# Attention and expert kernel: three PSUM work banks shared by a plan, other engine orders, PE kept busy at both ends, the last chain on VectorE

### Which function is being tuned?

```python
# x: (16, 4, 375) float32
def tok(x):                               # nine dilated causal conv blocks on 4 channels
    for i in range(9):
        h = relu(conv1d(x, conv_w[i], dilation=2 ** i, causal) + conv_b[i])
        x = x + batchnorm(h)
    return transpose(out_w @ x + out_b)   # (16, 375, 64)

def attn(x):                              # 8 heads of 32; q, k, v of layernorm(x), gate of x
    q, k, v = heads(layernorm(x) @ W_qkv.T)
    gate = sigmoid(x @ W_gate.T + b_gate)
    a = softmax(q @ k.T * 32 ** -0.5)     # over j
    out = einsum('bhij,bhid->bhjd', a, v) * gate   # sums over the queries i
    return x + out @ W_final.T + b_final

def ffn(x):                               # 8 binary experts
    g = sigmoid(x @ proj_w.T + proj_b) > 0.5
    w = einsum('be,eio->bio', g, weight)
    return einsum('bi,bio->bo', sign(x), sign(w)) * scale

h = tok(x)
h = h + attn(layernorm(h))
h = h + ffn(layernorm(h))
```

### What was edited?

The score banks stay four, numbered in one row. The packed sums no longer have a bank; they and all other results of PE share three banks, given out ahead of time by the new class Banks (the bank longest out of use, never the one that packed sums are open in). All four orders are new. After the last attention, from step 16 on, each engine follows a short list of its own. There PE runs extra matmuls on constant data between its tasks, as it does in the last convolution blocks (FILL) and before the last projections. In step 16 VectorE in place of GpSimd does the three operations of the normalisation, in the last step the output; the last packed sums are copied tile by tile, and the last total is read from PSUM by VectorE. The index tile is doubled, and the third gather of step 15 moves to step 16.

```diff
-FILL = (8, 1, 1, 1, 2, 1, 1, 1, 2)
+FILL = (8, 1, 1, 1, 2, 1, 2, 3, 3)
 ENTRY = PAIRS * C
 GROUPS = HG * TT
-BANKS = 2
+SB, WB = 4, 3
...
-    score sum score q1 score q0 score attend score k0 score score score final k1 score gate0 red0 score score v2 score
-    attend score score attend v1 score attend gate1 score red1 score score score red2 zT v0 red3 score logit red4 tokT
-    red5 score score attend attend score score
+    score score q1 sum score score k0 score attend q0 score score final v2 score score gate1 k1 score gate0 score red0
+    attend score red1 v1 score zT score score v0 red2 score logit score attend attend score red3 score red4 score tokT
+    score score attend score red5 score attend
     """.split()
 SCALAR = """
-    exp sum exp q1 exp exp q0 exp exp k0 exp exp exp k1 exp square exp exp gate0 v2 exp exp v1 exp exp exp gate1 sign
-    exp zT v0 exp exp tokT exp exp exp packed exp
+    exp exp exp sum q1 exp k0 exp exp q0 exp exp square v2 gate1 exp k1 exp gate0 exp exp exp v1 exp zT exp v0 sign exp
+    exp exp exp exp exp tokT exp exp exp packed
     """.split()
 VECTOR = """
-    max max max max inverse max q1 max inverse gate_old q0 max max k0 max prod0 final max inverse k1 max max prod1
-    variance inverse max max max max max prod2 max prod3 prod4 inverse max max gate_new prod5 inverse index max max max
+    max max inverse max max prod0 max max q1 max gate_old k0 max inverse q0 final max inverse variance max prod1 max
+    max k1 max max inverse prod2 max max max prod3 index max inverse max prod4 max max gate_new max inverse prod5 max
     max
     """.split()
 GPSIMD = """
-    values next1 values output values next2 values norm next3 values next4 values gather0 gather1 gather2
+    values next1 output values values norm values gather0 values next2 gather1 values next3 next4 gather2
     """.split()
+TENSOR_TAIL = "sum attend final red0 zT logit red1 red2 red3 red4 red5".split()
+SCALAR_TAIL = "sum square sign zT packed".split()
+VECTOR_TAIL = "inverse gate_old final variance prod0 norm prod1 prod2 index prod3 prod4 prod5".split()
+GPSIMD_TAIL = "values gather_old output norm gather0 gather1 gather2".split()
+BUSY_TAIL = {"final": 3, "red0": 5, "zT": 3, "logit": 2, "red1": 2, "red2": 1, "red3": 1, "red4": 1, "red5": 1}
+BUSY_LAST = {"red0": 14, "red1": 1, "red2": 6, "red3": 1, "red4": 2, "red5": 1, "sum": 2}
 REDS = [f"red{i}" for i in range(PARTS_X)]
-USES = [n for n in TENSOR if n not in ("score", "attend", *REDS)]
+USES = [n for n in TENSOR if n not in ("score", "attend", *REDS[1:])]
...
-FREED_BY_ACT = {"tokT", "sum", "gate0", "gate1", "zT", "v0", "v1", "v2"}
+FREED_BY_ACT = {"tokT", "sum", "gate0", "gate1", "zT", "v0", "v1", "v2", "red0"}
+FREED_AS = {"packed": "red0", "index": "logit"}
...
+class Banks:
+
+
+
+    def __init__(self):
+        self.banks, self.fills, self.frees, self.before = {}, {}, {}, {}
+        holder, order = [None] * WB, list(range(WB))
+        filled = by_act = by_dve = 0
+        for s in range(-2, STEPS):
+            late = s >= B
+            now = lambda n: n in USES and STAGE[n] in stages(s) and not (n == "red0" and s > B)
+            for name in SCALAR_TAIL if late else SCALAR:
+                use = FREED_AS.get(name, name)
+                if now(use) and use in FREED_BY_ACT:
+                    by_act += 1
+                    self.frees[s, use] = by_act
+            for name in VECTOR_TAIL if late else VECTOR:
+                use = FREED_AS.get(name, name)
+                if now(use) and use not in FREED_BY_ACT:
+                    by_dve += 1
+                    self.frees[s, use] = by_dve
+            pack = None
+            for name in TENSOR_TAIL if late else TENSOR:
+                if now(name):
+                    bank = next(k for k in order if k != pack)
+                    order.remove(bank)
+                    order.append(bank)
+                    if name == "red0":
+                        pack = bank
+                    else:
+                        filled += 1
+                    self.banks[s, name], self.fills[s, name], self.before[s, name] = bank, filled, holder[bank]
+                    holder[bank] = (s, name)
+                elif name == REDS[-1] and pack is not None:
+                    order.remove(pack)
+                    order.append(pack)
+                    pack = None
...
-        scores = psum("scores", [128, 2, 2, 512])
+        scores = psum("scores", [128, SB, 512])
         attend = psum("attend", [128, 512])
-        work = psum("work", [128, 3, 512])
+        work = psum("work", [128, WB, 512])
...
+        def pack(s, t, ring):
+
+            bank = work[:, ring.bank("red0"), :] if s <= B else scores[:, 1 + t, :]
+            return bank[:, TP * t:TP * t + TP]
...
                     if i == 1 and t == 0:
+                        keep_busy(2, LATER[1])
                         for k in range(2 * len(TABLE_AT), 2 * CHUNKS):
...
-                        geq(pe, pack_copied, s - 2)
+                    if i == 0 and s <= B:
+                        open_bank("red0")
                     for k in range(8 * u, 8 * u + 8):
-                        mm = pe.matmul(pack[:, TP * t:TP * t + TP], entry[0:TP, t, 128 * k:128 * k + 128], ident[0:TP, 0:TP],
+                        mm = pe.matmul(pack(s, t, ring), entry[0:TP, t, 128 * k:128 * k + 128], ident[0:TP, 0:TP],
                                        start=(k == 0), stop=(k == 15), skip_group_check=True)
...
-                    pe.wait_ge(pack_copied, s - 2)
+                    if s < B + 2:
+                        pe.wait_ge(work_act, ring.freed_before("red0"))
                     o = open_bank("sum")
                     for t in range(TT):
+                        if s == B + 2:
+                            pe.wait_ge(pack_copied, t + 1)
...
-                    geq(pe, exp_done, 24 * b + k - 3)
-                    pe.matmul(scores[0:TP, i // 2, i % 2, 0:N], slots[:, 0, i, hg, TP * t:TP * t + TP], slots[:, 1, i, hg, :],
+                    geq(pe, exp_done, 24 * b + k + 1 - SB)
+                    pe.matmul(scores[0:TP, (24 * b + k) % SB, 0:N], slots[:, 0, i, hg, TP * t:TP * t + TP], slots[:, 1, i, hg, :],
...
+                if s == B:
+                    pe.wait_ge(exp_done, 24 * B)
+                busy = BUSY_TAIL if s == B else BUSY_LAST if s > B else {}
                 k = g = 0
-                for name in TENSOR:
+                for name in TENSOR if s < B else TENSOR_TAIL:
+                    if name in busy and (name not in STAGE or STAGE[name] in st) and not (name == "sum" and s < B + 2):
+                        keep_busy(busy[name], scores[:, 0, :])
...
-                    act.wait_ge(reduced, TT * (s - 1))
-                    act.activation(pk[:], pack[:, 0:N], ACT.Copy).then_inc(pack_copied, 1)
+                    if s <= B:
+                        act.wait_ge(reduced, TT * (s - 1))
+                        act.activation(pk[:], work[:, ring.bank("red0"), 0:N], ACT.Copy).then_inc(work_act, 1)
+                    else:
+                        for t in range(TT):
+                            act.wait_ge(reduced, TT * (s - 2) + t + 1)
+                            act.activation(pk[:, TP * t:TP * t + TP], pack(s, t, ring), ACT.Copy).then_inc(pack_copied, 1)
...
+                    if s == B + 2:
+                        return
...
+                def normalise_last():
+
+                    dve.wait_ge(norm_link, 4 * (s - 1) + 1)
+                    wide = st3[:, 3].unsqueeze(2).to_broadcast([TP, TT, C])
+                    dve.tensor_tensor(zsg[:, :, 0, :], c3[:], wide, ALU.mult).then_inc(last_link, 1)
+                    dve.tensor_tensor(z3[:], c3[:], wide, ALU.mult).then_inc(last_link, 1)
+                    dve.wait_ge(last_link, 2)
+                    dve.tensor_tensor(zsg[:, :, 1, :], z3[:], zsg[:, :, 0, :], ALU.subtract).then_inc(split_ready, 1)
+
+                def output_last():
+
+                    dve.wait_ge(work_full, ring.filled("sum"))
+                    dve.wait_ge(stored, 16 * (s - 3))
+                    dve.wait_ge(norm_link, 4 * (s - 3) + 2)
+                    o = work[0:TP, ring.bank("sum"), 0:TT * PAIRS].rearrange("p (t c) -> p t c", c=PAIRS)
+                    even, odd = yy[:, :, :, 0], yy[:, :, :, 1]
+                    dve.tensor_scalar(dig[:], o, 1.0 / BASE, ROUND, ALU.mult, ALU.add).then_inc(last_link, 1)
+                    dve.wait_ge(last_link, 3)
+                    dve.tensor_scalar(big[:], dig[:], -ROUND, BASE, ALU.add, ALU.mult).then_inc(last_link, 1)
+                    dve.tensor_scalar(odd, dig[:], -ROUND, 1.0, ALU.add, ALU.mult).then_inc(last_link, 1)
+                    dve.wait_ge(last_link, 4)
+                    dve.tensor_tensor(even, o, big[:], ALU.subtract).then_inc(last_link, 1)
+                    dve.wait_ge(last_link, 6)
```

(87 more changed lines are left out.)

38 lines of the change are left out of this document (20 added, 18 removed).

### Where does the old version spend its time?

The page is one execution under the profiler, slowest core; times in us unless marked ns, Lnnn a source line. Parts: engine busy times, 40 slices in busy tenths (PEclk is TensorE's granted clock), DMA queues, the critical chain, the costliest instruction groups (busy, mean ns, idle before and its releaser), DMA issues.

```text
span 420.1 us, 9359 instructions
## 1 busy us (share of the span) xinstructions
PE 375.2 (89%) x3084; PEld 217.4 (52%) x3084; DVE 358.0 (85%) x861; ACT 332.9 (79%) x1045; POOL 270.2 (64%) x437
## 2 busy tenths in 40 slices
PE   7999957998999999999999999999999999987662
PEld 3444423445555555555555555555555555534562
DVE  5768597979999999999999999999999999996530
ACT  2643568999999999999999999999999999886100
POOL 6444894265767676767676767676768464666552
PEclk9975899999999999999999999999999999999556
DMA  7100224126263636353626262626262626242240
GB/s 143 28 1 0 105 99 191 54 95 225 75 195 113 198 110 201 108 202 105 207 102 207 102 211 97 211 96 216 96 214 92 218 96 227 94 142 84 79 159 9
DMA packets 29866, 54.71 MB, mean 130 GB/s; under 512 B 4361, under 2 KB 23129, under 8 KB 29818
## 3 DMA queue, kind: packets, MB, share of 16 engines
q1 hardware_dynamic: 22826, 28.90, 20.6%
q0 software_dynamic: 6912, 25.17, 18.1%
q10 hardware_dynamic: 80, 0.05, 0.1%
HBM read 26.95 MB, written 2.58 MB: 70 GB/s over the span
## 4 chain that ended last, share of the span: by engine, by line
POOL 44%; issue 24%; PE 13%; ACT 6%; DVE 6%; DMA 3%; SPq 2%; POOLq 1%; DVEq 0%
POOL entry L1063 9%; POOL vn L1038 7%; ACT probs L752 4%; POOL z L1051 3%; POOL st L1045 3%; POOL zsp L370 2%; PE scores L432 2%; POOL yo L1081 2%; POOL zsg L1053 2%; POOL yo L1083 2%; DVE mx L954 2%; PE scores L489 2%; POOL x L1047 2%; POOL cen L372 2%; POOL zsg L1050 2%
## 5 line engine op out<-in xcount | busy, mean ns | idle before, releaser
L752 ACT ACTIVATE probs<-scores,mx 125x375 f32<-125x375 f32 x384 | 220.5, 591 | 24.8 <-DVE mx L954 22.7
L954 DVE TENSOR_REDUCE mx<-scores 125x1 f32<-125x375 f32 x384 | 189.3, 537 | 11.1 <-PE scores L612 9.6
L612 PE MATMUL scores<-stack 128*125 128x375 f16 x384 | 117.5, 345 | 12.4 <-ACT probs L752 10.4
L1038 POOL TENSOR_TENSOR vn<-vv,ri 125x128 f32<-125x128 f32 x96 | 38.4, 400 | 90.4 <-DVE ri L940 90.3
L752 ACT ACTIVATION_READ_ACCUMULATOR probs<-scores,mx 125x1 f32 x384 | 84.8, 221 | 0.0
L612 PEld LDWEIGHTS scores<-stack 128*125 128x125 f16 x384 | 47.3, 135 | 72.2 <-ACT probs L752 53.3
L922 DVE TENSOR_TENSOR entry<-entry,sgn 125x1024 f16<-125x1024 f16 x96 | 77.7, 827 | 5.7 <-DMA entry<-sign_table,idx 5.7
L594 PE MATMUL attend<-probs,vn 125*32 125x375 f32 x768 | 77.1, 488 | 1.6 <-POOL vn L1038 1.6
L575 PE MATMUL work<-ident,entry 125*128 125x125 f16 x768 | 61.9, 229 | 7.1 <-DVE entry L922 7.0
L575 PEld LDWEIGHTS work<-ident,entry 125*128 125x128 f16 x768 | 52.8, 105 | 14.3 <-DVE entry L922 10.4
L1063 POOL DMA_INDIRECT entry<-sign_table,idx x48 | 47.4, 986 | 18.0 <-issue 14.6
(11 more groups left out here) (141 smaller groups left out, 607.8 us busy)
## 6 DMA issues: line engine op xcount, KB each, us to landing
stack<-qk SPq DMA_DIRECT2D x128, 187.5 KB, 2.4
out<-yo SPq DMA_DIRECT2D x16, 93.8 KB
sign_table<-table SPq DMA_DIRECT2D x1, 1024.0 KB, 4.2
entry<-sign_table,idx POOLq DMA_INDIRECT x48, 5.6
w<-in_w_in SPq DMA_DIRECT2D x2, 256.0 KB, 6.9
cw<-in_conv_w SPq DMA_DIRECT2D x1, 384.0 KB, 4.4
ow<-in_out_w SPq DMA_DIRECT2D x1, 260.0 KB
bits<-in_c_bits SPq DMA_DIRECT2D x1, 128.0 KB
```

The costliest lines, as they stand in the source:

```text
L612: pe.matmul(scores[0:TP, i // 2, i % 2, 0:N], slots[:, 0, i, hg, TP * t:TP * t + TP], slots[:, 1, i, hg, :], start=True, stop=True).then_i ...
L752: act.activation(probs[:, g % SLOTS, i, :], scores[0:TP, h % 2, i % 2, 0:N], ACT.Exp, scale=-1.0, bias=mx[:, g % SLOTS, i:i + 1], accum_ou ...
L954: dve.tensor_reduce(mx[:, k // 4 % SLOTS, k % 4:k % 4 + 1], scores[0:TP, k // 2 % 2, k % 2, 0:N], AX.X, ALU.min).then_inc(max_ready, 1)
L1038: pool.tensor_tensor(vn[:, g % SLOTS], vv[which][:, t, 128 * hg:128 * hg + 128].rearrange("p (h d) -> p h d", d=D), ri[:, g % SLOTS, :].un ...
```

### How long did it take before?

| | before |
|---|---|
| median of 3 runs | 418.94 us |
| profiled execution | 421.95 us, span 420.1 us |
| PE busy | 375.2 us (89%) |
| VectorE (DVE) busy | 358.0 us (85%) |
| ScalarE (ACT) busy | 332.9 us (79%) |
| GpSimd (POOL) busy | 270.2 us (64%) |
| exponentials, x384 | 220.5 us, 591 ns each, and 84.8 us for reading the sums |
| maxima, x384 | 189.3 us, 537 ns each |
| table products, x96 | 77.7 us, 827 ns each |

### What did the forecast say?

The prediction took DVE to bound the full steps, with nothing overlapping the last chain at the end. From 418.9 us it subtracted 2 (full steps), 7 (end) and 1 (first part) for 409 us, range 402.5 to 415.5.

### Did it help?

The kernel now needs 3.6% less time.

The changed kernel takes 404.22 us (median of 4 runs, 403.56 to 405.11) against 418.94 us, ratio 0.9644 (0.9619 to 0.9669): 14.7 us less. Its profiled execution took 404.13 us with a span of 402.3 us.

A forecast was written before the change was run, and what follows sets the result against it.

The forecast's parts named there:

- the end: After the last attention, where nothing overlaps the last chain: the surer part, several shortened pieces together saving 7 us.
- the full steps: Attention steps: the new order gives back a third of a 0.5 us hole per step, about 2 us, uncertainty 4 us.
- the first part: Before the first exponential: more filler may raise the low clock at the last projections but costs itself, 1 us net.
- Closing the hole of the maximum gives time back: Full steps: splitting the two adjacent attend groups returns a third of the 0.5 us hole per step, about 2 us.
- DVE is the limit of the full steps: Full steps: DVE bounds them, busy 21.17 of 22 us, with ScalarE at 20.56.
- the last exponential to the variance power: At the end: one DVE product no longer stands ahead of the variance, saving 0.6 us.
- normalisation on DVE: After the last attention: three DVE operations of about 0.35 us replace GpSimd's normalisation, saving 1.8 us.
- transposed tokens to indices: At the end: packed sums standing before the logits (0.84 us) move behind them, saving 0.7 us.
- The copies by tile, the total read from PSUM and the last operations on DVE: At the end: sums copied by tile, total read from PSUM, last six operations moved from GpSimd to DVE: 2 us saved.
- the last 32 packed sums: At the end: from 3.21 us at a low clock to about 1.2 with PE kept busy and fewer left, saving 2 us.
- The strongest way to the other side: Full steps: DVE or ScalarE waiting behind PE costs 0.75 us each, 12 us in all, about 423 us; chance slower 0.08.

### Why was the prediction right on the time, and which terms were mis-sized?

The forecast was 409 us (402.5 to 415.5), faster; measured were 404.22 us against 418.94. The direction held, and the order of the terms did not: the forecast had the end as the sure and large gain and the full steps as the small one. That the time lies in the range is in part luck: the steps gave 6.4 us more than forecast and the first part 1 more, the end 2.7 less. With the end as large as forecast the time would have been about 401.5 us, below the range.

- **The full steps: forecast 2 us, measured 8.4.** This is the main cause of the gain. The forecast held that the new bank plan can only remove short holes in VectorE's (DVE's) work and credited a third of a 0.5 us hole in each step. In fact a step fell from 20.94 to 20.36 us, and new orders and shared banks do it only together: with the old orders on the new bank plan the step stayed at 20.92 us, and with the new orders but the packed sums in their own bank the kernel took 438.09 us, more than before the change. In that kernel PE waited 19.5 us (from 129 to 340 us) for DVE to empty a bank ahead of the projections, up to 2.2 us at a time with scores behind it; with the third bank shared it waits 7.1 us. Which of the four orders brings how much was not separated.
- **"Closing the hole of the maximum gives time back" was wrong.** With one score put between the two attend groups of the old order, the kernel took 421.42 against 420.42 us, and the hole stayed at 0.52 us, now with the score waiting for an exponential.
- **"DVE is the limit of the full steps" was half right.** Before the change, halving two of six table products took 0.75 us of DVE's work and 0.42 us of the step. In the changed kernel the same edit took 0.33 us of DVE's work and left the step at 20.36 us. Those two products lie beside the chain of work that ended last there, and a third product, 1.26 us long where it meets GpSimd, lies on it. One step of that chain is 14.5 us of PE, 3.7 of DVE and 1.3 of ScalarE; PE is busy 19.34 us of a step, DVE 19.83, ScalarE 19.15. What limits the changed step stays open, since no run shortened work of PE or of ScalarE, or that third product. The new orders took 0.28 us a step off DVE (three products slowed by GpSimd became one) and 0.36 us of busy time off ScalarE; how the 0.58 us divides was not separated.
- **The end: forecast 7 us, measured 4.3.** Three pieces came about nearly as forecast: the last exponential to the variance power 0.7 us (forecast 0.6), normalisation on DVE 1.5 (1.8), transposed tokens to indices 0.9 (0.7). The copies by tile, the total read from PSUM and the last operations on DVE gave about 2.2 us up to the last add (2), and 1.4 us came behind it, which no term had. The term that failed is the last 32 packed sums: forecast 2 us less, measured 3.25 against 3.21 us, because extra matmuls that keep PE busy stand among them (1.3 us). Without any extra matmul at the end they took 3.54 us, and the end 30.7 us in place of 29.8, so they are worth 0.9 us on the whole. What was missed is a loss: packed sums that moved behind the logits are what frees the buffer of the first gather, which started 1.23 us after the indices in place of 0.27; the product after the last gather came 2.4 us later after the indices than before, about 1 us of it a longer transfer in that execution. With the second packed sum put ahead of the logits this was gone (7.25 us in place of 9.52). The end became 29.1 us, but two other kernels with the late gather have 29.3 and 29.4: there PE with its fillers sets the end, not the gather.
- **The first part: forecast 1 us, measured about 2.** The forecast was that more filler raises the low clock but costs itself. The profiled executions differ by 5.1 us there, but the one of before was 3.0 us above its own median. With the old filler counts put back the clock from 24 to 36.5 us fell from 1.00 to 0.75, the first exponential started at 53.1 us against 50.3, and the kernel took 407.29 us in runs from 405.23 to 410.33.
- **The strongest way to the other side,** waits of DVE and ScalarE behind PE in the full steps, did not come in the changed kernel, but is real: without the shared third bank the kernel took 438.09 us, and with GpSimd's old order alone put back 549.15 us.

### What carries over to other kernels?

An extra buffer and a new order of in-order engines are one change: judge neither by running it alone, since here the buffer alone gave nothing in the steps and the order alone made them 25 us longer than before. Before crediting a hole on the busiest engine, ask what paces the engine that fills it; and to learn whether the busiest engine is the limit, shorten some of its work and look at the step; choose a piece that lies on the chain, since a piece beside it tells only of its own place. When work is moved behind something on the last chain, look at which buffers that work frees. Matmuls that only keep PE busy stand in PE's own order, and 14 of them made up 3.02 us of the last chain in three kernels here and in that with the second sum earlier.

### What did the runs show of the hardware that was not expected?

- PE was busy all 12.50 us from 24 to 36.5 us both before and after, with a granted clock of 0.55 and 1.00: a full busy share doesn't show at which level (1.2 or 2.4 GHz) the matmuls run. The same six matmuls of 65x390 took 4.32 us with the old filler counts and 2.35 us with the new ones.
- With the same filler counts, the start of the first exponential lay between 50.7 and 55.4 us in four profiled executions (of four kernels). With the new counts it lay between 49.9 and 51.6 in seven.
- A table product of DVE (1024 elements of f16, 0.68 us) grows to as much as 1.34 us when it meets GpSimd's elementwise work, and the first gather of the last sequence, issued while DVE's products ran, took 1.50 us to issue, where the two behind it took 0.94 and the same one before the change, with DVE idle, 1.04.
